# One piece of memory per partition for the loads of x, V's weights and the key/query weights in a fused transformer layer

### What does this kernel compute?

```python
mod = (silu(c) @ wmod).reshape(4, 6, 1, -1)           # c: (4, 1024), wmod: (1024, 6144)
sa, ca, ga, sb, cb, gb = (mod[:, i] for i in range(6))
# ga and gb: kept in sign, at least 0.25 in magnitude
h = layernorm(x) * (1 + ca) + sa                      # x: (4, 4096, 1024) f32
q, k, v = split(h @ w_qkv)                            # 16 heads of 64
x = x + ga * (softmax(q @ k.T * 64 ** -0.5) @ v @ w_proj + b_proj)
h = layernorm(x) * (1 + cb) + sb
up = silu(fp4(h) @ fp4(w_gate).T) * (fp4(h) @ fp4(w_up).T)   # 2816 wide, blocks of 16
return x + gb * (fp4(up) @ fp4(w_down).T)
```

### What does the change do?

The host lays three inputs out anew, so that what one transfer brings to a partition is contiguous in memory. A slice of x was 8 runs of 2 KB per partition and is one run of 16 KB; V's weights were 8 runs of 4 KB and are one of 32 KB; the key and query weights of a pair were 2 transfers of 8 runs of 512 B each per partition and are one transfer of one run of 8 KB. What lands in the core's memory is the same, and so is the order of the issues.

```diff
-    x_in = nc.dram_tensor("x", [D, N], F32, kind="ExternalInput").ap()
-    wqkv_in = nc.dram_tensor("wqkv", [D, 3 * D], F32, kind="ExternalInput").ap()
+    x_in = nc.dram_tensor("x", [NSL, P, KC, SL], F32, kind="ExternalInput").ap()
+    wqk_in = nc.dram_tensor("wqkt", [NPP, P, KC, 2 * P], F32, kind="ExternalInput").ap()
+    wv_in = nc.dram_tensor("wvt", [P, KC, D], F32, kind="ExternalInput").ap()
...
-    xr = x_in.rearrange("(p c) n -> p c n", c=KC)
-    wqkv_r = wqkv_in.rearrange("(p c) n -> p c n", c=KC)
...
-        e.dma_start(xs[0][:], xr[:, :, 0:SL]).then_inc(d_x[0], 16)
+        e.dma_start(xs[0][:], x_in[0]).then_inc(d_x[0], 16)
...
-            e.dma_start(xs[s][:], xr[:, :, SL * s:SL * (s + 1)]).then_inc(d_x[s], 16)
+            e.dma_start(xs[s][:], x_in[s]).then_inc(d_x[s], 16)
...
-                e.dma_start(xs[s % 3][:], xr[:, :, SL * (s + 3):SL * (s + 4)]).then_inc(d_x[s % 3], 16)
+                e.dma_start(xs[s % 3][:], x_in[s + 3]).then_inc(d_x[s % 3], 16)
...
-                    e.dma_start(x_own[:, :, SL * s:SL * (s + 1)], xr[:, :, SL * s:SL * (s + 1)]).then_inc(d_xr, 16)
+                    e.dma_start(x_own[:, :, SL * s:SL * (s + 1)], x_in[s]).then_inc(d_xr, 16)
...
-            for u in range(2):
-                e.dma_start(wqk[pp % 2][:, :, P * u:P * (u + 1)],
-                            wqkv_r[:, :, D * u + P * pp:D * u + P * (pp + 1)]).then_inc(d_wqk[pp % 2], 16)
+            e.dma_start(wqk[pp % 2][:], wqk_in[pp]).then_inc(d_wqk[pp % 2], 16)
...
-        e.dma_start(wv_sb[:], wqkv_r[:, :, 2 * D:3 * D]).then_inc(d_wv, 16)
+        e.dma_start(wv_sb[:], wv_in[:]).then_inc(d_wv, 16)
...
-                e.wait_ge(d_wqk[pp % 2], 32 * (pp // 2 + 1))
+                e.wait_ge(d_wqk[pp % 2], 16 * (pp // 2 + 1))
...
-    wqkv = np.ascontiguousarray(np.asarray(L0_attn_w_qkv, np.float32))
+    wqkv = np.asarray(L0_attn_w_qkv, np.float32).reshape(P, KC, 3, NPP, P)
+    wqk = np.ascontiguousarray(wqkv[:, :, 0:2].transpose(3, 0, 1, 2, 4).reshape(NPP, P, KC, 2 * P))
+    wv = np.ascontiguousarray(wqkv[:, :, 2].reshape(P, KC, D))
...
-            "x": np.ascontiguousarray(xroll),
-            "wqkv": wqkv, "wproj": wproj, "bproj": bp_col,
+            "x": np.ascontiguousarray(xroll.reshape(P, KC, NSL, SL).transpose(2, 0, 1, 3)),
+            "wqkt": wqk, "wvt": wv, "wproj": wproj, "bproj": bp_col,
```

### Where does the old version spend its time?

How to read it: one execution, slowest core, us unless ns; L and a number is a source line. 1 busy time by engine, 2 the same in 40 slices (tenths; PEclk the granted TensorE clock), 3 DMA queues, 4 the chain that set the end, 5 groups by cost and what they waited for, 6 DMA issues and landing times.

```text
span 2085.0 us, 31661 instructions; the slowest of 8 cores (2070.9 to 2085.0 us)
## 1 busy us (share of the span) xinstructions
PE 1779.9 (85%) x10416; PEld 625.7 (30%) x10416; DVE 1581.8 (76%) x1713; ACT 1417.4 (68%) x1504; POOL 74.9 (4%) x111
## 2 busy tenths in 40 slices
PE   0399999999999999999999976895877885787868
PEld 0144422233232332322322321231332332333323
DVE  0688578777686876868777778758798999995891
ACT  1666499999999999999999997865632322321310
POOL 0000010000000000000000010000000000000001
PEclk9699999999999999999999998997998998998998
DMA  9545555231322313232132264100332342333333
GB/s 242 133 122 151 128 167 181 68 92 42 98 72 48 111 52 97 73 77 85 46 93 72 67 178 143 35 27 2 140 120 92 112 147 79 126 133 124 101 122 131
DMA packets 122940, 215.10 MB, mean 103 GB/s; under 512 B 68384, under 2 KB 68640, under 8 KB 118816
## 3 DMA queue, kind: packets, MB, share of 16 engines
q1 hardware_dynamic: 89520, 140.73, 21.9%
q0 software_dynamic: 32688, 68.16, 12.3%
q10 hardware_dynamic: 576, 4.19, 0.6%
HBM read 186.98 MB, written 34.47 MB: 106 GB/s over the span
## 4 chain that ended last, share of the span: by engine, by line
PE 51%; DVE 16%; DVEq 13%; DMA 8%; ACT 8%; issue 4%; ACTq 1%; SPq 0%; POOLq 0%
PE s_ps L1282 13%; PE pv_ps L1302 11%; PE aux L1212 10%; PE sm_ps L1315 6%; ACT pb L659 5%; DVEq L1121 3%; PE v_ps L1197 3%; DVEq L1090 3%; DMA wm<-wmod 2%; DVE qt L1120 2%; DMA xs<-x 2%; DVE qt L1123 2%; PE pj_ps L1366 2%; DVEq L1106 2%; PE dn_ps L1436 1%
## 5 line engine op out<-in xcount | busy, mean ns | idle before, releaser
L659 ACT ACTIVATE pb<-s_ps,negc 128x1024 bf16<-128x1024 f32 x1024 | 1050.0, 1126 | 34.2 <-PE s_ps L1284 24.5
L1282 PE MATMUL s_ps<-qb,kb 64*128 64x512 bf16 x1024 | 395.0, 386 | 39.5 <-ACT pb L659 28.9
L1284 PE MATMUL s_ps<-qb,kb 64*128 64x512 bf16 x1024 | 398.5, 389 | 0.0
L1302 PE MATMUL pv_ps<-pb,vb 128*64 128x512 bf16 x2048 | 321.5, 394 | 14.8 <-DVE so L963 12.4
L1212 PE MATMUL aux<-h,wqk 128*128 128x512 bf16 x768 | 282.7, 389 | 0.0
L698 ACT ACTIVATE qa<-qt 128x2048 bf16<-128x2048 f32 (+1 forms) x32 | 57.7, 1803 | 219.3 <-DVE qt L1108 219.3
L1315 PE MATMUL sm_ps<-pb,ones 128*32 128x512 bf16 x2048 | 205.7, 392 | 0.0
L1409 PE MATMUL dn_ps<-h2q,wgu 128*128 128x512 bf16 x704 | 162.6, 387 | 37.8 <-DVE hq L1139 21.2
L1282 PEld LDWEIGHTS s_ps<-qb,kb 64*128 64x128 bf16 x1024 | 94.8, 93 | 308.3 <-issue 306.5
L1212 PEld LDWEIGHTS aux<-h,wqk 128*128 128x128 bf16 x768 | 72.5, 96 | 206.5 <-issue 195.2
L748 DVE TENSOR_REDUCE wqs<-wtile 128x256 f32<-128x2048 f32 (+2 forms) x34 | 120.5, 3544 | 6.5 <-DMA wq_dr<-wout 5.2
(11 more groups left out here) (142 smaller groups left out, 2335.5 us busy)
## 6 DMA issues: line engine op xcount, KB each, us to landing
wgu<-wq_dr SPq DMA_DIRECT2D x44, 1024.0 KB, 5.1
wd<-wq_dr SPq DMA_DIRECT2D x41, 512.0 KB, 4.3
xs<-x SPq DMA_DIRECT2D x8, 2048.0 KB, 12.9
wtile<-wmod POOLq DMA_DIRECT2D x16, 1024.0 KB, 5.3
wq_dr<-wout SPq DMA_DIRECT2D x32, 512.0 KB, 3.1
wtile<-wgate POOLq DMA_DIRECT2D x11, 1024.0 KB, 7.9
wtile<-wup POOLq DMA_DIRECT2D x11, 1024.0 KB, 7.9
wtile<-wdown POOLq DMA_DIRECT2D x10, 1024.0 KB, 7.3
```

The lines of the kernel that those rows point to most:

```text
L659: e.activation(pbuf[G % NPB][:], s_ps[G % 2][:], AF.Exp, bias=negc[pp % 2][:], scale=0.125).then_inc(s_E, 1)
L1282: e.matmul(s_ps[G % 2][:, 0:512], kb[u][0:64, P * kt:P * (kt + 1)], qb[u][0:64, QS * qs:QS * (qs + 1)], start=True, stop=True, tile_positi ...
L1284: e.matmul(s_ps[G % 2][:, 512:1024], kb[u][64:128, P * kt:P * (kt + 1)], qb[u][64:128, QS * qs:QS * (qs + 1)], start=True, stop=True, tile ...
L1302: i = e.matmul(pv_ps[64 * hi:64 * hi + 64, :], vb[pp % 2][:, kt + u, 64 * hi:64 * hi + 64], pbuf[(G + u) % NPB][:, QS * hi:QS * (hi + 1)], ...
```

### What were the times without the change?

| what | value |
|---|---|
| time, median of 3 (lowest, highest) | 2084.73 us (2084.42, 2228.71) |
| profiled execution: time, span of the slowest core (core 5) | 2086.59 us, 2085.0 us |
| spans of the 8 cores | 2070.9 to 2085.0 us |
| busy share PE / VectorE / ScalarE | 85% / 76% / 68% |
| chain that ended last, whole span, by engine | PE 51%, DVE 16%, DVEq 13%, DMA 8%, ACT 8% |
| stage 1 on the chain: transfer of `wm` ends | 51.96 us |
| stage 1 on the chain: ScalarE's shift and scale of slice 0 starts | 91.49 us |
| stage 1 on the chain: first product of V on it | 118.52 us |
| DMA packets, whole span | 122940, 215.10 MB, 68384 of them under 512 B |
| transfers of key/query weights | 16 of 256 KB, median 7.3 us to landing |

### Did it help?

New time over old: 0.9944, so faster.

The kernel takes 2073.21 us, the median of 5 runs (2072.28 to 2209.68), against 2084.45 us before, the median of 5 runs (2083.42 to 2228.71); the ratio is 0.9944 (95% interval 0.9927 to 0.9961). It is 11.2 us faster, and the change is within 2%. In some executions of any of these kernels the cores of one die show a lower granted clock and take some per cent longer: the medians in this document include them, the ratios do not. The profiled execution has a span of 2071.1 us on its slowest core, core 1.

A forecast was written before the change was run, and what follows sets the result against it. The prediction took the first 52 us, with DMA engines 94% busy at 243 GB/s, as the only place affected; between gains of 11 and 20 us it took 13: 2084.7 - 13 = 2072 us, range 2061 to 2083 us.

The forecast's parts named there:

- two terms: Start of the kernel: slice 0 landing by 37 us if all else went first, and wm's first piece some 4 us later.
- The change acts in the first 52 us alone: Start of the kernel: time changes only there, DMA engines 94% busy at 243 GB/s while engines wait; the rest moves along.
- The queues share by turns of a piece: Start of the kernel: slice 0 is late from queue sharing, landing some 38 us after csil against 12.9 us alone.
- 11 us if all else went first: Start: csil and slice 0 end at 8.9 MB over 243 GB/s, 37 us; wm's first piece at 41 us.
- 20 us if slice 0 won its turns: Start: slice 0 wins its turns against the other queues, wm lands near 32 us, 20 us gained.
- 13 us taken between them: Whole kernel: gain used for the forecast, 2084.7 - 13 = 2072 us, last pieces of wm keeping part back.
- the step of 4 us: Start: wm's first piece, behind slice 0 in the same queue, lands some 4 us after it, 41 against 37 us.
- The 12.9 us: Loads of x: the time the prediction gave for such a slice loaded alone.
- V's 32 KB runs may crowd out the queue that holds slice 0: Start, strongest way to a slower kernel: slice 0 and wm land near 60 us, 2093 us; over 2% slower given 0.02.
- fall of the rate to 180 GB/s: Start, in the slower case: V's 32 KB runs make the mixed traffic fall to about 180 GB/s.
- Later slices, x_own and the key/query weights change nothing: After the start: no gain; TensorE busy 22.00 of 22.00 us at 148 to 170 us, other loads far ahead of use.

### Why the prediction came true, and which of its terms were mis-sized

The prediction was 2072 us, between 2061 and 2083; measured were 2073.21 us, 11.2 us less than before at a ratio of 0.9944 (0.9927 to 0.9961). The place and the mechanism were right, but that the time is so near is in part luck, as two terms were off in opposite directions (third point below). The main cause is one load. In the first 52 us, with the DMA engines 94% busy, slice 0 of x stood in 2 KB runs against other queues' runs of 8 KB (wm) and 4 KB (V's weights) and got a small share: it was there only at 47.1 us, some 15 us after all four of ScalarE's pieces of wm (32 us), and the first piece of wm behind it in its queue came with it, at 51.0 us. In 16 KB runs slice 0 is there at 24.1 instead of 47.1 us (means of eight cores), and the first piece of wm at 38.5. With that one load put back to 2 KB runs, and all else of the change kept, the kernel took 2086.03 us, ratio 1.0005 (0.9992 to 1.0017); with that one load changed, and nothing else, it took 2064.66 us, ratio 0.9896 (0.988 to 0.9913).

Point by point:

- *The change acts in the first 52 us alone.* Shown. The shift and scale of slice 0 began 11.1 us earlier, and attention, stage 3 and the end followed by 11.5, 11.3 and 10.1 us in the traces.
- *The queues share by turns of a piece, so longer runs get a larger share.* That the share grows with the length of a run is borne out by three things. Laying out x anew made ScalarE's unchanged pieces of wm later (median 19.1 us before, 23.1 us with only x laid out anew, 31.6 us when V's weights had 32 KB runs too). V's weights in 32 KB runs landed in about 25 us instead of 43, at the others' cost. And with the old 2 KB runs everywhere, but ScalarE's pieces (and V's weights behind them) issued only once slice 0 had landed, slice 0 came at 22.7 us and the kernel took 2068.25 us, ratio 0.9913 (0.9884 to 0.9942): it was not the length of a run by itself that helped, but the share against the other queues. Turns by run are one explanation of that; another, such as a fixed number of runs in flight per queue, would give the same order and isn't told apart here. The Trainium skill, page "DMA: Bandwidth & Descriptors", section "Queues, rings and completion order", says that each DMA engine goes round its queues packet by packet; the traces agree, if such a packet is one run here, and the profile does count one packet per run (slice 0's new layout alone took 896 packets from the count, 1024 runs less 128). A higher rate is not what made the gain: over the first 28 us, in which slice 0 landed, the rate was 230 GB/s with the change and 243 before, and over the first 52 us 255 against 243. Where only x was laid out anew it was 266 GB/s over the first 28 us, so there a few us of the 20.8 may be rate.
- *11 us if all else went first (slice 0 at 37 us, wm 4 us later at 41 us), 20 us if slice 0 won its turns (wm near 32 us); 13 us taken between them.* Here the terms were mis-sized, in opposite ways, and the 13 us were a choice between two cases, neither of which came. Slice 0 came at 24.1 us, much earlier than 37. But the step of 4 us from slice 0 to the first piece of wm, 4.0 us in the traces before (means), took 14.4 us: that piece's 8 KB runs now met ScalarE's pieces, which had all landed by 32 us before and now took until 47 us, and V's 32 KB runs, which had been of 4 KB. The sum of 38.5 us lies between the two cases, and the third piece of wm kept back a little more (45.1 instead of 55.7 us, 10.6 us of gain, where the first piece had gained 12.6). The 12.9 us that the prediction gave for a slice alone are the median of eight loads, some of them beside other transfers, so they don't measure a lone one.
- *V's 32 KB runs may crowd out the queue that holds slice 0.* The prediction named this as its strongest way to a slower kernel. The mechanism is real, though it didn't decide the sign. With V's weights left in 4 KB runs and the rest of the change kept, slice 0 was there at 19.5 us and the step from it to wm took 7.9 us, the first product with wm began at 27.5 instead of 38.5 us, and the kernel took 2063.85 us, ratio 0.989 (0.987 to 0.9909). Beside x in 16 KB runs V's new layout costs 10 us, half of what x's brings. With x in its old layout V's new one neither cost nor brought more than 1 us at the start (shift and scale at 89.6 against 90.5 us): what it does depends on the layout of the load that it meets. The prediction's fall of the rate to 180 GB/s did not come: it was 255 GB/s.
- *Later slices, x_own and the key/query weights change nothing.* Shown within the intervals, which are 3 to 5 us to either side: slice 0's load alone gave as much as all of x (0.9896 and 0.989), and the key/query weights made no difference (0.989 with them and without). For `x_own` there was little to change: its four loads keep their number of packets, as a slice lies there in 2 KB stretches. Loads of a slice went from a median of 12.9 to 11.9 us, but TensorE was busy for 22.00 of 22.00 us at 148 to 170 us before and after.

Not tried: the load of V's weights in 32 KB runs but issued later, and runs of slice 0 longer or shorter than 16 and 2 KB; so the share as a function of run length is known here only at these points.

### What carries over to other kernels?

Where several queues load at once and the DMA engines are saturated, the length of a contiguous run acted as a priority here: give the longest runs to what is needed first, and leave in short runs, or hold back, what is needed late, such as V's weights here, which landed at 37 us and were first used near 86. A load made "better" for its own sake can cost the critical one more than it wins, so change layouts one tensor at a time and look at what the unchanged transfers do. The cheapest test of whether a transfer suffers from its own rate or from sharing is to hold the others back.

### What did the runs show of the hardware?

One transfer's run length moves others' landing by tens of percent with the DMA engines about equally busy (94 to 98% of the first 52 us): 1 MB pieces in unchanged 8 KB runs took a median of 19.1, 23.1 and 31.6 us in three kernels (before, x laid out anew, the whole change). It also bears on how long the issuing side is held. These are the issues of SyncE for four pieces of wm, behind slice 0, before the change, after it, and in the kernel before with ScalarE's pieces of wm and V's weights held back until slice 0 had landed:

```profile
2.24 20.31 SPq L390 DMA_DIRECT2D wm<-wmod  x4
```

```profile
1.97 2.71 SPq L389 DMA_DIRECT2D wm<-wmod  x4
```

```profile
2.23 4.76 SPq L390 DMA_DIRECT2D wm<-wmod  x4
```

Behind a transfer of 1024 runs that shared the DMA engines with two other queues SyncE was held for 20.3 us over four issues, behind one of 128 runs for 2.7 us, and behind the same 1024 runs with the other queues held back for 4.8 us. So it takes both, many runs and a small share. SyncE's next issue was at 58 us before the change, so no later issue was delayed; it could be in a queue with urgent work behind. A second thing: the cast load of V's weights went from 42.7 to 25.5 us by its layout, which brought the kernel nothing, and beside slice 0 in 16 KB runs cost it 10 us.
